# Products of zeros at the stage borders, flags in rows of their own, alternating loads at the end

## What was changed

TensorE gets products of a ones matrix with 256 columns of zeros at both borders; they write banks that nobody reads. The flags (chosen or not) of each stage-B tile go to memory in rows of their own, GpSimd takes the power of the layer norm ahead of the scatters, and the logits alternate between two banks. The table of the first eight experts is made in two halves; a product spreads it to the 96 partitions, and no table goes through memory. The seeds of y of the last two tiles are issued behind the first gathers. At the end three pieces of the first buffer are loaded early, the others alternate with those of the second, and the last piece is split in two.

```diff
+PIECES = [(j, j + 2) for j in range(0, NT - 2, 2)] + [(NT - 2, NT - 1), (NT - 1, NT)]
+EARLY = 3
...
+            sp.wait_ge(y_added[0], 32 * (E2 // 2))
+            for q in range(EARLY):
+                load_rows(0, q)
+            sp.wait_ge(y_added[1], 32 * (E2 // 2))
             for q in range(LAST):
+                load_rows(1, q)
+                if q + EARLY < LAST:
+                    load_rows(0, q + EARLY)
+            for q in range(LAST):
                 sp.wait_ge(out_made, q + 1)
...
+            def keep_warm(bank, times):
+
+                for _ in range(times):
+                    pe.matmul(ps[:, bank, 0:2 * P], ones[:, :], zero[:, 0:2 * P], start=True, stop=True)
...
             sum_squares(NB - 1, CH - 1)
+            pe.wait_ge(zeroed, 1)
+            keep_warm(PS + 2, 8)
             turn_r(NB - 1, CH - 1, o_normed, NT - 1)
+            keep_warm(PS + 2, 3)
             project_o(NB - 1, CH - 1, NT - 1, 3 * NB)
+            keep_warm(PS + 2, 20)
...
-                at_least(pe, routed, 2 * k + p)
+                at_least(pe, routed, 2 * k + p - 1)
                 for q in range(KC):
-                    m = pe.matmul(ps[:, BL, 0:E2], x2T[:, q, :], router[:, q, :], start=(q == 0), stop=(q == KC - 1))
+                    m = pe.matmul(ps[:, BL[p], 0:E2], x2T[:, q, :], router[:, q, :], start=(q == 0), stop=(q == KC - 1))
...
             route((SLOT_T - 2) % 2, (SLOT_T - 2) // 2)
+            keep_warm(BH, 3)
             turn_x2((SLOT_T - 1) % 2, (SLOT_T - 1) // 2, (SLOT_T - 1) % 4)
             route((SLOT_T - 1) % 2, (SLOT_T - 1) // 2)
...
+            keep_warm(BH, 15)
...
+            def spread_table(done, size=GE):
+
+                pe.wait_ge(tab_masked, done + 1)
+                at_least(pe, place_made, done)
+                pe.matmul(ps[0:HALF, 7, 0:size * NBB], spread[0:size * NA, :], tab[0:size * NA, 0:size, :].rearrange("r n b -> r (n b)"),
+                          start=True, stop=True).then_inc(tab_spread, 1)
...
+            pe.wait_ge(c_half, 2)
+            ahead_of(first, 0, 1)
+            keep_warm(BH, 8)
+            table(0, 0, GE // 2)
+            spread_table(0, GE // 2)
+            keep_warm(BH, 2)
+            table(1, GE // 2, GE // 2)
+            keep_warm(BH, 2)
+            spread_table(1, GE // 2)
+            ahead_of(second, 1, 2)
+            keep_warm(BH, 3)
+            pe.wait_ge(tstep, 7)
...
             c_turn(0, 0, 0, 0)
+            keep_warm(CG + 1, 2)
             experts(pe, c_expert, between)
...
+            act.wait_ge(y_seeded[0], 16 * (SLOT_T - SLOT_T // 2))
+            act.wait_ge(y_seeded[1], 16 * (SLOT_T // 2))
             copy_x(0, 0)
...
+            first, second = slice(0, GE), slice(GE, E2)
+            dve.wait_ge(flags_in, 16)
+            so_far(first, 0)
+            places(first, 0, 0)
+            one_hots_b(0, 0, GE // 2)
+            one_hots_a(0, 0, GE // 2)
+            hot_ids(0, 0, GE // 2)
+            one_hots_b(0, GE // 2, GE // 2)
+            mask_table(0, GE // 2)
+            one_hots_a(0, GE // 2, GE // 2)
+            cut_table(0, 0, GE // 2)
+            hot_ids(1, GE // 2, GE // 2)
+            so_far(second, 2)
+            mask_table(1, GE // 2)
+            cut_table(1, GE // 2, GE // 2)
+            places(second, 1, 6)
...
+            dve.wait_ge(y_seeded[0], 16 * (SLOT_T - SLOT_T // 2))
+            dve.wait_ge(y_seeded[1], 16 * (SLOT_T // 2))
             copy_x(0, 0)
             keep_w(0, 0, 0, 0)
+            dve.wait_ge(tab_made, 2)
+            one_hots_b(1)
+            one_hots_a(1)
...
             def b_tile(j, p, k, left, place):
                 if left == 2:
                     gather(j + 2, p, k + 1, (place + 2) % 4)
-                if is_later(j):
-                    scatter(j - 2, p, k - 1, (place - 2) % 4)
                 pool.wait_ge(mv_made, NT + 2 * k + p + 1)
...
                 pool.tensor_tensor(rstd2[:, :], ve2[:, :], minus_half[:, 0:1], ALU.pow).then_inc(rstd_made, 1)
+                if is_later(j):
+                    scatter_flags(j - 2, p, k - 1, (place - 2) % 4)
+                    if left:
+                        scatter_x2(j - 2, p, k - 1, (place - 2) % 4)
+                        seed_y(j - 2, p, k - 1, (place - 2) % 4)
...
+            scatter_flags(*tile_of(SLOT_T - 2))
+            scatter_x2(*tile_of(SLOT_T - 3))
+            seed_y(*tile_of(SLOT_T - 3))
+            scatter_flags(*tile_of(SLOT_T - 1))
             for j in (SLOT_T - 2, SLOT_T - 1):
-                scatter(j, j % 2, j // 2, j % 4)
+                scatter_x2(*tile_of(j))
...
+            pool.wait_ge(x2_kept[0], 16 * (SLOT_T - SLOT_T // 2))
+            pool.wait_ge(x2_kept[1], 16 * (SLOT_T // 2))
+            pool.wait_ge(place_made, 1)
+            for n in range(3):
+                c_gather(n)
+            for j in (SLOT_T - 2, SLOT_T - 1):
+                seed_y(*tile_of(j))
```

More of the change, by code:

```diff
@@ L53 @@
 ROW = D + E2
-LAST = 8
-LT = NT // LAST
+PIECES = [(j, j + 2) for j in range(0, NT - 2, 2)] + [(NT - 2, NT - 1), (NT - 1, NT)]
+LAST = len(PIECES)
+EARLY = 3
 SPARE = 2 * P
@@ L166, in build @@
         token_of_slot_d = nc.dram_tensor("token_of_slot", (SLOTS, 1), I32, kind="Internal").ap()
-        token_of_place_d = nc.dram_tensor("token_of_place", ((E2 + GE) * CAP, 1), I32, kind="Internal").ap()
+        flags_d = nc.dram_tensor("flag_rows", (TOK + SPARE, E2), F32, kind="Internal").ap()
         eye, cos, sin, dk, lam, nw, dq, block_diag, wg1 = unpack("attn_pack", ATTN_PACK)
-        before, ids, tile_no, n_iota, ab_iota, place_no, diag8 = unpack("sort_pack", SORT_PACK)
+        before, ids, tile_no, n_iota, ab_iota, place_no, diag8, row_ids, spread, own_b = unpack("sort_pack", SORT_PACK)
         raw = sb("raw", [P, 4, KC, D])
@@ L260, in build @@
         w_sum = take("w_sum", [P, 1]); w_inv = take("w_inv", [P, 1])
-        not_chosen = take("not_chosen", [P, E2])
+        flags = take("flags", [P, 4, E2])
+        b_end = cut[0]
         before_b = sb("before_b", [P, P], BF16)
         same_expert = sb("same_expert", [P, E2, NT], BF16)
-        ones_b = sb("ones_b", [P, P], BF16)
         ab_h = sb("ab_h", [P, NA + NBB], F16)
         ids_h = sb("ids_h", [P, NT], F16)
-        cut[0] = 0
-        wnat = take("wnat", [P, NT, E2])
-        sel = take("sel", [P, NT, E2], BF16)
+        cut[0] = b_end
+        flag_rows = take("flag_rows", [P, NT, E2])
         sel_t = take("sel_t", [P, E2, NT], BF16)
         sel_so_far = take("sel_so_far", [P, E2, NT], BF16)
[L274 to L281, removed]
+        count = take("count", [P, E2, NT])
+        place_i = take("place_i", [P, E2, NT], I32)
+        a_i = take("a_i", [P, E2, NT], I32)
+        b_i = take("b_i", [P, E2, NT], I32)
+        a_h = take("a_h", [P, E2 + GE, NT], F16)
+        b_h = take("b_h", [P, E2 + GE, NT], F16)
         hot_a = take("hot_a", [P, NT, GE, NA], F16)
@@ L285, in build @@
         tab = take("tab", [GE * NA, GE, NBB])
-        tab_r = take("tab_r", [GE * NA, NBB])
-        tab_spare = take("tab_spare", [GE * NA, NBB])
-        tab_i = take("tab_i", [GE * NA, NBB], I32)
+        own = take("own", [HALF, GE, NBB])
+        at_place = take("at_place", [HALF, 2 * GE])
+        spare_place = take("spare_place", [HALF, 2 * GE])
         wgu = [raw[:, k, :, :].rearrange("p a b -> p (a b)")[:, 0:KC * 2 * FI].rearrange("p (k o) -> p k o", k=KC) for k in range(2)]
@@ L297, in build @@
         ha_hi, ha_lo, hc, hc_hi = by_parity(x_hi), by_parity(x_lo), by_parity(o_hi), by_parity(o_lo)
-        place_token = take("place_token", [HALF, E2 + GE, 2], I32)
+        place_token = sb("place_token", [HALF, (E2 + GE) * 2], I32)
+        cut[0] = 0
         xg = whole(w_lo).bitcast(F32).rearrange("p e k n -> p (e k n)")[0:HALF, 0:4 * 2 * ROW].rearrange("p (a h n) -> p a h n", a=4, h=2)
@@ L305, in build @@
         ye = take("ye", [HALF, 2, 2, D])
-        cut[0] = 0
+        stat3 = take("stat3", [P, NT, 6]); mv3 = take("mv3", [P, NT, 2]); ve3 = take("ve3", [P, NT]); rstd3 = take("rstd3", [P, NT])
+        shift3 = take("shift3", [P, NT])
+        assert cut[0] <= b_end
+        cut[0] = ARENA - NT * D
         y_all = take("y_all", [P, NT, D])
         y2_all = whole(w_lo).bitcast(F32).rearrange("p e k n -> p (e k) n")
-        stat3 = sb("stat3", [P, NT, 6]); mv3 = sb("mv3", [P, NT, 2]); ve3 = sb("ve3", [P, NT]); rstd3 = sb("rstd3", [P, NT])
-        shift3 = sb("shift3", [P, NT])
         ps = ctx.enter_context(nc.psum_tensor("ps", [P, 8, 512], F32))
@@ L529, in _ @@
             load_up(1, 1, 0)
[L532 to L561, removed]
-                rows_d, rows, arrived = ((y_d, y_all, y_in), (y2_d, y2_all, y2_in))[p]
[L563 to L566, removed]
+            sp.wait_ge(flags_kept[0], 16 * (SLOT_T - SLOT_T // 2))
@@ new lines, in _, with rows_of, load_rows @@
+            sp.wait_ge(flags_kept[1], 16 * (SLOT_T // 2))
```

(183 more changed lines are left out.)

86 lines of the change are left out of this document (33 added, 53 removed).

## The computation

```python
x = layernorm(x + attn(x))     # chunked linear attention, 16 heads of 32, chunks of 128, gated group norm, @ Wo
x = layernorm(x + xattn(x))    # the token's id picks one of 4 experts: silu(x Wg[e]) * (x Wu[e]) @ Wd[e], all 512 wide
x = layernorm(x + ffn(x))      # router: 8 of 48 experts, at most 192 tokens each
# ffn:
logits = x @ gate_weight.T                       # experts that are not kept get -inf
top_v, top_i = top_k(softmax(logits), 8);  top_v = top_v / sum(top_v)
pos = (number of earlier tokens that chose the same expert)
valid = pos < 192
xb[e, pos] = x[token]                            # gathered
y = (silu(xb @ Wg[e]) * (xb @ Wu[e])) @ Wd[e]    # 512 -> 192 -> 512
out[token] += y * top_v * valid
```

## Where the time went without the edit

| | |
|---|---|
| median of 3 runs | 1000.11 us |
| profiled execution, its own time | 996.64 us |
| span of the profile | 994.8 us |
| busy: PE, PEld, DVE, ACT, POOL | 826.4, 705.3, 638.1, 401.1, 453.5 us |
| 330 to 350 us (first border): PE busy, granted clock | 8.70 us, 0.72 |
| 350 to 364 us | 6.27 us, 0.55 |
| 400 to 440 us (stage B): PE, DVE, POOL busy, granted clock | 36.36, 29.68, 16.23 us, 1.00 |
| 540 to 580 us (second border): PE busy in 40 us, granted clock | 8.17 us, 0.50 |
| 600 to 640 us (stage C): PE busy, granted clock | 38.87 us, 1.00 |
| 960 to 980 us (end): PE busy, DMA share, rate | 0 us, 0.86, 283 GB/s |

### Profiler output for the unedited kernel

The page is one execution under the profiler, slowest core; times in us unless marked ns, Lnnn a source line. Parts: engine busy times, 40 slices in busy tenths (PEclk is TensorE's granted clock), DMA queues, the critical chain, the costliest instruction groups (busy, mean ns, idle before and its releaser), DMA issues.

```text
span 994.8 us, 17953 instructions
## 1 busy us (share of the span) xinstructions
PE 826.4 (83%) x5706; PEld 705.3 (71%) x5707; DVE 638.1 (64%) x1442; ACT 401.1 (40%) x805; POOL 453.5 (46%) x424
## 2 busy tenths in 40 slices
PE   6899999999997559988893189999999999999600
PEld 5778887877786348878882078888888888888500
DVE  6777567657765536777774747666676667675415
ACT  5332232333223213333221035665665665665404
POOL 0322432342343123444432047777677677776435
PEclk9999999999999679999996589999999999999855
DMA  9621211121111032222222169999999999999686
GB/s 321 241 97 44 68 61 42 42 84 42 42 62 34 11 122 70 84 99 97 89 77 78 23 178 258 276 277 259 268 278 254 281 273 259 274 273 269 112 268 240
DMA packets 79291, 154.92 MB, mean 156 GB/s; under 512 B 17136, under 2 KB 17264, under 8 KB 78864
## 3 DMA queue, kind: packets, MB, share of 16 engines
q1 hardware_dynamic: 57280, 99.42, 30.7%
q0 software_dynamic: 21968, 54.95, 22.8%
HBM read 110.25 MB, written 44.09 MB: 155 GB/s over the span
## 4 chain that ended last, share of the span: by engine, by line
PE 56%; DVE 17%; issue 10%; DMA 7%; POOL 6%; ACT 2%; DVEq 0%; POOLq 0%; SPq 0%; ACTq 0%
PE ps L879 17%; PE ps L583 14%; PE ps L892 10%; PE ps L868 3%; PE ps L689 2%; DVE arena L1268 2%; DMA w_lo<-y_rows 2%; POOL y_rows L1695 2%; DMA arena<-y_rows 2%; POOL arena L1671 1%; POOL x_rows L1693 1%; PE ps L611 1%; PE ps L620 1%; PE ps L724 1%; PE ps L629 1%
## 5 line engine op out<-in xcount | busy, mean ns | idle before, releaser
L879 PE MATMUL ps<-arena,raw 128*128 128x192 f32 x1152 | 198.8, 330 | 3.5 <-DVE arena L1548 3.1
L879 PEld LDWEIGHTS ps<-arena,raw 128*128 128x128 f32 x1152 | 189.8, 191 | 13.1 <-DVE arena L1548 8.6
L1737 POOL DMA_INDIRECT y_rows<-arena x96 | 153.4, 1598 | 92.6 <-issue 71.8
L1728 POOL DMA_INDIRECT w_lo<-x_rows,arena x96 | 103.5, 1078 | 55.1 <-issue 28.6
L583 PE MATMUL ps<-w_hi,x_hi 128*128 128x512 f32 (+1 forms) x332 | 78.2, 358 | 4.3 <-DVE x_lo L1310 3.5
L1577 DVE TENSOR_TENSOR w_hi<-raw,w_hi 128x512 fp32r<-128x512 f32 x48 | 33.2, 692 | 64.4 <-ACT w_hi L1081 53.9
L1064 ACT ACTIVATE arena<-ps,arena 96x512 f32<-96x512 f32 x48 | 32.8, 683 | 103.0 <-PE ps L892 103.0
L583 PE MATMUL ps<-w_lo,x_hi 128*128 128x512 f32 (+1 forms) x332 | 74.2, 346 | 0.0
L583 PE MATMUL ps<-w_hi,x_lo 128*128 128x512 f32 (+1 forms) x332 | 74.1, 346 | 0.0
L892 PE MATMUL ps<-w_hi,x_hi 128*96 128x512 f32 x192 | 63.4, 412 | 12.6 <-issue 6.0
L1624 POOL TENSOR_TENSOR arena<-arena,attn_pack 128x512 f32<-128x512 f32 x12 | 16.8, 1403 | 114.1 <-DVE arena L1203 114.1
(11 more groups left out here) (219 smaller groups left out, 1793.2 us busy)
## 6 DMA issues: line engine op xcount, KB each, us to landing
raw<-in_gu SPq DMA_DIRECT2D x48, 768.0 KB
raw<-in_dn SPq DMA_DIRECT2D x48, 256.0 KB
raw<-in_dn SPq DMA_DIRECT2D x48, 128.0 KB
y_rows<-zero SPq DMA_DIRECT2D x20, 256.0 KB
arena<-in_xT SPq DMA_DIRECT2D x16, 256.0 KB
x_res<-in_x SPq DMA_DIRECT2D x16, 256.0 KB, 2.8
raw<-in_ctxw SPq DMA_DIRECT2D x1, 4096.0 KB, 14.3
x_rows<-x1o SPq DMA_DIRECT2D x16, 256.0 KB, 2.0
```

Of the source, the lines that this page charges most:

```text
L879: m = pe.matmul(out, wgu[p][:, q, part * P:(part + 1) * P], xgT[:, p, q, :], start=(q == 0), stop=(q == KC - 1))
L1728: pool.indirect_dma_start(out=xg[:, place, h, :], out_offset=None, in_=x2_d, in_offset=bass.IndirectOffsetOnAxis(ap=place_token[:, n, h:h ...
L1737: pool.indirect_dma_start(out=(y_d, y2_d)[p], out_offset=bass.IndirectOffsetOnAxis(ap=place_token[:, n, h:h + 1].bitcast(U32), axis=0), in ...
```

## Expected

The matrix engine bounds the big stages, waiting at borders for chains of small steps and mid-stage for a loop through other engines. First border 4, middle 8, second border 11 net, end 3: 26 us less, 974 us, range 963 to 986.

## On the chip

The kernel now needs 2.9% less time.

The kernel with the change takes 970.78 us (median of 4 runs, 969.42 to 972.00) against 999.97 us before: ratio 0.9709, 95% interval 0.9683 to 0.9736. The profiled execution has a span of 969.2 us instead of 994.8 us.

The account below looks back on a forecast made before the run.

Parts of the forecast that it names:

- The sum and the time: Whole kernel: the gains at both borders, middle stage and end sum to 26 us, giving 974 us, range 963 to 986.
- Fillers at the first border: First border: filling the matrix engine's pauses gives back about 4 us, if the fillers end before their wait does.
- The middle stage: Middle stage: power ahead of scatters and a second logits bank give 8.4 us a tile, 8 us on some 15 tiles.
- the 9.02 us of the prediction: Middle stage: the time taken for one tile before the change, with 8.4 us counted after it.
- The lists of places: Second border: early flags, halved table and no memory trip of the places cut 29.65 us by about 19 us.
- The forecast's 29.65 us: Second border before the change: time from the last row scatter to the first gather of expert inputs.
- The seeds of y behind six gathers: Second border: the first expert's copies wait for the last two seeds, taking 8 us back, 11 us net.
- The end: End: the same 12.6 MB at 283 GB/s; alternating loads and earlier sums give about 3 us.
- The way to a slower time: 66 fillers run at half clock, 58 us of work, some 30 us not fitting the pauses: 1004 us; slower 0.01.

## Afterwards

### Why the prediction was right, and which steps missed

The main cause of the measured 29 us is the second border, the path from the last routed tile to the first expert product: it fell from 53.65 us to 39.51 us. What shortened it is the chain for the lists of places (which token stands at which place of which expert), not the products of zeros. With all 66 products of zeros left out the kernel still took 973.44 us against 970.78 us with them, and the second border 40.14 us. Up to the first gather of expert inputs 19.2 us were saved: in the traces, 4.2 us come from an earlier choice in the last tile, 1.8 us from issuing flags that do not wait for the weights, 2.8 us from scattering and reading them, and 10.4 us from VectorE's shorter list and the missing trip of the table through memory (1.43 and 1.94 us, with two waits). These four were read off the two traces; none of them was undone as a whole by itself.

- **The sum and the time.** Forecast was 26 us less, at 974 us; measured were 29 us, at 970.78 us. The sum came out close partly by luck, as its errors have both signs.
- **Fillers at the first border, 4 us.** The stretch fell by 4.0 us, and without fillers it rose by 5.3 us, with the granted clock at 0.57 instead of 1.00 from 350 to 366 us. So this step was right, to about 1 us: the stretch took 30.9 to 32.3 us in six traces with the same fillers, and 36.18 us without them, 1.3 us more than before, a gap that stays open. Twelve products of 512 columns took 3.08 us with fillers and 5.36 us without. The Trainium skill's page "TensorE: Matmul & The Clock Gate", section "What's actually happening", says that a gate halves the array's clock after idleness and that work restores it. This trace agrees, with those two durations.
- **The middle stage, 8 us.** This step missed: it was mis-sized, 4.9 us measured. The prediction took the loop in which GpSimd's scatters precede the power of the layer norm to be all that held a tile, and set 8.4 us for every tile without it. From the fifth tile on a tile averaged 8.91 us before (the 9.02 us of the prediction was among the longest, and less 8.4 it is not the 0.5 us that was counted) and 8.57 us with the change: some took 8.4 us, others 8.7 to 8.95 us. So 0.34 us were gained on 14 tiles, and not 0.5 us on 15. With the scatters put back ahead of the power, VectorE waited 13.3 us for it again (16.1 us before, 0.7 us with the change), yet the stage was only 2.2 us longer. The second bank of logits gave nothing within the stage: 152.71 us with one bank, 153.09 us with two.
- **The lists of places, 19 us saved to the first gather.** The total was right: 45.80 us to 26.60 us after the last tile's down products. The split was not: the three causes that the prediction named (flags ahead of the weights, a halved table, no trip of the places) gave 15.0 us, and 4.2 us came from the last tile's choice being marked earlier, which it did not count here. With one bank for the logits that choice came 1.45 us later, so part of the 4.2 us is the second bank's. The forecast's 29.65 us also ended at the second gather; the first was issued 1.25 us before. The Trainium skill's page "DMA: Bandwidth & Descriptors", section "Latency and other measured facts", says that even a tiny transfer does not finish a trip to memory in less than about 0.8 us. The table's two trips here took 1.43 and 1.94 us.
- **The seeds of y behind six gathers, 8 us given back.** The mechanism was right and its size was not: 4.7 us. The copy of the first expert's turned rows started 1.56 us after their turning began before, and 6.29 us after it with the change. With the seeds issued ahead of the gathers the copy came 4.3 us earlier. The six gathers and two seeds kept GpSimd from 545.77 to 556.14 us, but most of that ran beside other work that the copy needs: the rows were turned at 553.1 us and VectorE's own list ended at 553.5 us, so the copy at 557.92 us lost only what came after. The net of the border was 14.1 us, where 11 us were forecast.
- **The end, 3 us.** This step missed by more than half: 7.4 us. It held the end to the bytes, at the 283 GB/s of the busiest stretch before. That was no ceiling: from 940 to 953 us the change moved 351 GB/s, and the page before already had 321 GB/s in its first slice. What the change removed is a wait for loads: with all loads of one buffer ahead of the other again the end took 49.48 us instead of 42.48 us (42.4 to 44.2 us in six traces with the change's order), because the first sum started 18.6 us instead of 9.7 us after the last expert's first scatter-add. From the third piece on VectorE's sums and row statistics set the pace, at 2.6 us a piece.
- **The way to a slower time**, fillers that stay at half the clock and overrun the pauses, did not come about: the clock held at 1.00 through the first border's fillers (336 to 366 us). At the second border five fillers did run slowly (4.98 us for the five, with a granted clock of 0.76 from 541 to 551 us), but the copy that opens stage C waited for the seeds anyway.

### What to carry to other kernels

Cut a change that claims one thing into its stretches before crediting it. Here the products of zeros are worth 5.9 us at the two borders and 2.7 us in the whole time, of 29 us, and the larger part is a shorter chain of small steps between two stages. The whole times of such kernels also carry what the edit did not touch: the first stage alone varied by 5.5 us between traces. When two steps sit in one engine's list, look which one opens the next stage: two scatters issued ahead of six gathers instead of behind them brought the first expert's copy 4.3 us forward, and the kernel to 963.67 us from 970.78 us, of which 3.2 us lie in the untouched first stage. And a rate read from one stretch is not what the transfers can do: 283 GB/s stood for the end, and 351 GB/s were reached there.

### What was not expected

Fillers stand in TensorE's list, so they can hold real work. With the last two seeds of y issued ahead of the first gathers the clock fell before the table of the first four experts (0.58 from 533 to 541 us), and eight products of zeros took 6.75 us, where the change's took 3.70 us. From the timelines, first with the seeds early, then the change (L636 is the filler, L1542 VectorE's step that makes the table's input, L846 the table's products):

```profile
533.46 6.75 PE L636 MATMUL ps<-zero,ones 128*128 128x256 f32 x16
...
538.03 0.96 DVE L1542 TENSOR_TENSOR arena<-arena,ids_h 128x768 f16<-128x768 f16 x1
...
540.14 0.65 PE L846 MATMUL ps<-arena 128*48 128x64 f16 x16
```

```profile
537.00 3.70 PE L636 MATMUL ps<-zero,ones 128*128 128x256 f32 x16
...
540.89 0.96 DVE L1542 TENSOR_TENSOR arena<-arena,ids_h 128x768 f16<-128x768 f16 x1
...
541.91 0.65 PE L846 MATMUL ps<-arena 128*48 128x64 f16 x16 [1.21 <-DVE arena L1542]
```

The table's products start 0.06 us after VectorE's step in the change (540.89 + 0.96 to 541.91) and 1.15 us after it with the seeds early.

Stage B's tiles did not level out once GpSimd's power was taken ahead of its scatters. From the fifth tile on, the steps between the first down products of neighbouring tiles were 8.76, 8.39, 8.52, 8.72, 8.95, 8.39, 8.43, 8.85, 8.92 us and so on, with long ones returning about once in each pass of the program's loop over four tiles. ScalarE's copy of the hidden features, just before these products, stands idle for some 1.3 to 1.5 us in the short steps and 1.7 to 1.9 us in the long ones; the profile puts that partly to TensorE's transposes and partly to no wait at all. What lengthens these steps stays open.
